# Token 0's transposes moved into the second slot, and one window projection moved ahead of two transposes of x

## The chip, the cores and the metric

One core of a Trainium2 chip runs the whole program. The time is microseconds on the device for one launch, as the median of the runs taken.

## The reference

The layer is one transformer block with adaptive layer norm on x of 8 batches, 1024 tokens and 256 features. Its modulation comes from a small product of a conditioning vector:

```python
h = layernorm(x) * (1 + ca) + sa
x = x + ga * attention(h)
h = layernorm(x) * (1 + cb) + sb
x = x + gb * ffn(h)
```

The attention has 16 heads of width 16. Token 0 is global: its query attends to all 1024 tokens (softmax over 1024), and its result replaces row 0. The other tokens are cut into eight windows of 64 tokens, one at every 128; only the tokens in a window attend, and only to their own window. The tokens between windows get the output bias alone. The feed-forward part has 1024 hidden features, binarised weights (sign times a mean magnitude) and an exact GELU.

## The kernel before, in words

The program has two stages with a block of instructions each, all five engines written out by hand and held together by semaphores. The first stage (`phase_a`) does the attention, one round for each of the 8 batches. The second (`phase_b`) does the feed-forward part in 16 units of 512 tokens. The change touches the first stage alone, and there TensorE's order and the order of two PSUM banks.

A round of batch b is a software pipeline. Batch b's windows go through softmax and mixture in four groups of heads, m = 0 to 3; batch b-1's attended rows are projected with Wo and added to x; batch b+1 is transposed, modulated and projected into keys and queries. Each engine has its own list of steps in its `iteration` function, run in order; nothing is reordered at run time. The steps that matter here, with TensorE's first:

- `scores(b, m)` (L491) multiplies queries and keys of group m. VectorE's `shift_scores` (L974) takes the row maximum and subtracts it (L986), ScalarE's `exponentials` (L853) takes the exponential (L855), and VectorE's `invert_sums` (L991; L995, L999) sums and inverts. `turn_probs(b, m)` (L511, L520) transposes the probabilities in 8 transposes, and ScalarE's `copy_turned` (L867, L874) copies them out.
- `turn_x(b + 1, .., half, c)` (L463, L469) transposes 4 tiles of the next batch into one bank; the four steps are called X00, X01, X10 and X11. ScalarE's `modulate` (L795, L804, L805) takes each out: two instructions for X00 and X01, one for X10 and X11.
- `window_out(b - 1, .., two)` (L550, L556) projects half of the last batch's attended rows: W0 and W1, 8 matmuls each. VectorE's `gate_out` (L1054, L1060) multiplies by the gate and frees the bank; GpSimd's `add_out` (L1415) adds the product to x, and SyncE stores it (`store_win`, L366).
- Token 0 has a chain of small steps through its own bank `small`. `global_exp` (L847, L850) on ScalarE takes the exponential of its 1024 scores, `global_turn` (L585, L590) transposes them, `take_turn` (L1083) copies them out on VectorE, `global_mix` (L593, L598) multiplies them with the normalised x, and `take_mix` (L1090) copies that out.

Eight kinds of product share two PSUM banks (`stage`) in turn. The tuple `RING` (L38) gives the order of the 16 uses in a round. Use n goes to bank n % 2, and a step on TensorE first waits (`ring_bank`, L451) until the earlier uses of its bank have been taken out by ScalarE or VectorE. So the order in `RING` also says who has to be done before a step may start. Before the change the uses run V0, V1, I1, X00, X01, X10, X11, W0, K0, I0: X11 has the bank of X01, W0 that of X10, K0 that of X11 and I0 that of W0.

VectorE's order in the stretch is: `shift_scores(b, 1)`, `take_context(b - 1, 1)` (L1052), `take_turn(b)`, statistics of batch b+2, `invert_sums(b, 1)`, `gate_out(b - 1, 0)`, `shift_scores(b, 2)`, `take_mix(b)`. ScalarE's is: values, the exponential of group 0, values, `global_exp`, `take_inverse` (L839), `copy_turned(b, 0)`, X00, X01, the exponential of group 1, X10, X11, `copy_turned(b, 1)`, the keys K0.

Of the kernel before, what the change touches and what calls it, by code (L numbers as in the profile page):

```python
# [22 lines left out]
F = 1024  # L23
# [11 lines left out]

RING = ("V0", "V1", "I1", "X00", "X01", "X10", "X11", "W0", "K0", "I0", "Q0", "G", "F", "K1", "W1", "Q1")  # L38
RING_FIRST = ("X00", "X01", "X10", "X11", "K0", "Q0", "K1", "Q1", "G")
RING_LAG = {"V0": 0, "V1": 0, "I0": 0, "F": 0, "I1": -1, "W0": -1, "W1": -1}  # L40
RING_BEFORE = 22
# [2 lines left out]
def positive(value):  # L44

    return not isinstance(value, int) or value > 0


def known_below(value, limit):

    return not isinstance(value, int) or value < limit


def known_from(value, limit):
    return not isinstance(value, int) or value >= limit
# [12 lines left out]
def ring_uses(it):  # L68

    if it < 0:  # L70
        return list(RING_FIRST)
    uses = [n for n in RING if 0 <= it + RING_LAG.get(n, 1) < NB]
    return uses + ["A2"] if it == NB - 1 else uses


def ring_use(name, b):
# [3 lines left out]
    if isinstance(it, int):  # L80
        n = sum(len(ring_uses(k)) for k in range(-1, it)) + ring_uses(it).index(name)
        return n + 1, n % 2, n // 2 + 1
    n = RING.index(name)
    return (RING_BEFORE + len(RING) * (it - 1) + n + 1, n % 2,
            RING_BEFORE // 2 + len(RING) // 2 * (it - 1) + n // 2 + 1)

# [62 lines left out]
def phase_a(nc, psum, ident, modt, neg_half, x_pair, h_full, first, ffn, x1_stored, x_in_loaded,  # L149
            x, wq, bq, wk, bk, wv, bv, wo, bo, w1, w1t, b1, w2t, b2, ct, wmod, wkt, ident_in, hmask_in, gates, x1):  # L150
    with ExitStack() as ctx:
# [169 lines left out]
        def pair(b, m):  # L321

            return SLOTS * b + m

        def small_use(b, k):

            return 4 * b + k
# [112 lines left out]
        def _(pe):  # L440
# [10 lines left out]
            def ring_bank(name, b):  # L451

                n, bank, nth = ring_use(name, b)
                if positive(nth - 1):
                    pe.wait_ge(stage_free[bank], nth - 1)
                return stage[bank]

            def taken(name, b):

                n, bank, nth = ring_use(name, b)  # L460
                pe.wait_ge(stage_free[bank], nth)
# [19 lines left out]
            def project_v(b, two):  # L481

                bank = ring_bank(f"V{two}", b)
                for p in (2 * two, 2 * two + 1):
                    tok = slice(p * P, (p + 1) * P)
                    done = exact(bank[:, (p % 2) * E:(p % 2 + 1) * E],
                                 [(h_hi[:, e, tok], h_lo[:, e, tok]) for e in range(EC)],
                                 [(w_hi[:, WV, e, :], w_lo[:, WV, e, :]) for e in range(EC)])
                done.then_inc(stage_full, 1)

            def scores(b, m):  # L491

                n, c = pair(b, m), m // 2
                if m % 2 == 0:

                    if isinstance(b, int) and b == 0:
                        taken(f"K{c}", b)
                    taken(f"Q{c}", b)
                if positive(n):
                    pe.wait_ge(shifted, n)  # L500
                for p in range(4):
                    for j2 in range(2):
                        rows = slice(32 * (2 * (m % 2) + j2), 32 * (2 * (m % 2) + j2) + 32)
                        for par in range(2):
                            tok = slice(p * P + par * WIN, p * P + (par + 1) * WIN)
                            done = nc.tensor.matmul(score[j2][64 * par:64 * par + 64, p * P:(p + 1) * P],  # L506
                                                    q_full[rows, c, tok], k_split[rows, c, :, tok],
                                                    start=True, stop=True)
                done.then_inc(score_full, 1)

            def turn_probs(b, m):  # L511

                n = pair(b, m)
                pe.wait_ge(exp_done, n + 1)
                if positive(n):
                    pe.wait_ge(turned_copied, n)
                for j2 in range(2):
                    for p in range(4):
                        at = j2 * 512 + p * P
                        done = nc.tensor.transpose(turned[j2][:, p * P:(p + 1) * P], prob[:, m % 2, at:at + P],  # L520
                                                   ident[:])
                    done.then_inc(turned_full, 1)
# [27 lines left out]
            def window_out(b, par, two):  # L550

                bank = ring_bank(f"W{two}", b)
                pe.wait_ge(ctx_done, 2 * b + 2)
                for p in (2 * two, 2 * two + 1):
                    for c in range(EC):
                        done = nc.tensor.matmul(bank[:, (p % 2) * E:(p % 2 + 1) * E],  # L556
                                                ctx_full[:, par, c, p * P:(p + 1) * P], w_o[:, c, :],
                                                start=c == 0, stop=c == EC - 1)
                done.then_inc(stage_full, 1)
# [25 lines left out]
            def global_turn(b):  # L585

                pe.wait_ge(g_exp_done, b + 1)
                pe.wait_ge(small_free, small_use(b, HOP_BACK))
                for u in range(2):
                    done = nc.tensor.transpose(small[:, u * P:(u + 1) * P], g_score[:, u * P:(u + 1) * P], ident[:])  # L590
                done.then_inc(small_full, 1)

            def global_mix(b, par):  # L593

                pe.wait_ge(small_free, small_use(b, TURN))
                for u in range(2):
                    for t in range(QUARTERS):
                        done = nc.tensor.matmul(small[PAD * t:PAD * (t + 1), E:2 * E],  # L598
                                                g_prob_t[:, u, PAD * t:PAD * (t + 1)], x_n[:, par, 2 * t + u, :],
                                                start=u == 0, stop=u == 1)  # L600
                done.then_inc(small_full, 1)
# [66 lines left out]
            def global_totals():  # L668

                pe.wait_ge(g_taken, G_SPREAD)  # L670
                nc.tensor.matmul(small[:, 0:NB * H], ones[:], g_spread[:].rearrange("p b h -> p (b h)"),
                                 start=True, stop=True).then_inc(g_product, 1)
# [26 lines left out]
            def iteration(b, par):  # L699
                cur, prev, nxt = known_below(b, NB), known_from(b, 1), known_below(b, NB - 1)  # L700
                last = isinstance(b, int) and b == NB - 1

                if prev:
                    turn_probs(b - 1, 3)
                if cur:
                    project_v(b, 0)
                    project_v(b, 1)
                    scores(b, 1)
                if prev:
                    turn_inverse(b - 1, 1)  # L710
                    mix(b - 1, 1, 1 - par)
                if isinstance(b, int) and b == NB:
                    global_out()
                if cur:
                    global_turn(b)

                if cur:
                    turn_probs(b, 0)
                if nxt:
                    turn_x(b + 1, 1 - par, 0, 0)  # L720
                    turn_x(b + 1, 1 - par, 0, 1)
                if cur:
                    scores(b, 2)
                    global_mix(b, par)
                if nxt:
                    turn_x(b + 1, 1 - par, 1, 0)
                    turn_x(b + 1, 1 - par, 1, 1)
                if prev:
                    window_out(b - 1, 1 - par, 0)
                if cur:  # L730
                    turn_probs(b, 1)
                if nxt:
                    project(b + 1, "K0", WK, 0)
                if cur:
                    turn_inverse(b, 0)
                    scores(b, 3)
                if nxt:
                    project(b + 1, "Q0", WQ, 0)
                    global_scores(b + 1, 1 - par)
                if cur:  # L740
                    global_flip(b)
                    mix(b, 0, par)

                if cur:
                    turn_probs(b, 2)
                if last:
                    global_totals()
                if nxt:
                    project(b + 1, "K1", WK, 1)
                    scores(b + 1, 0)  # L750
                    global_hop(b + 1)
                if prev:
                    window_out(b - 1, 1 - par, 1)
                if nxt:
                    project(b + 1, "Q1", WQ, 1)
                    global_hop_back(b + 1)
                if last:
                    mean_w2()
                if last:
                    global_values()  # L760
# [1060 lines left out]
```

## Time and profile before

| what | value |
|---|---|
| median of 3 runs | 597.21 us (595.2, 597.21, 602.33) |
| the profiled execution | 602.16 us, of which the span is 600.3 us |
| mean granted TensorE clock of the profiled execution | 0.966 of full speed |
| TensorE busy | 524.8 us (87%) |
| VectorE busy | 442.4 us (74%) |
| ScalarE busy | 371.7 us (62%) |
| GpSimd busy | 293.9 us (49%) |

The first stage's rounds run from about 51 us to about 315 us of the span, the second stage from about 330 us to the end. Busy shares are averages over both. A busy TensorE can still be slow: its clock has two levels, 2.4 GHz (1.00 in the profile) and 1.2 GHz (0.50).

### The profile page before, as it was taken

How to read it: one execution, taken by the hardware profiler on the slowest of the kernel's cores; microseconds unless marked ns; L12 is line 12 of the kernel's file. 1: busy time of each engine (PE TensorE's matmuls, PEld its weight loads, DVE VectorE, ACT ScalarE, POOL GpSimd, SP SyncE). 2: the span in 40 equal slices, each digit the busy share in tenths (PEclk: the TensorE clock that was granted, in tenths of full speed). 3: DMA queues.
4: the chain of work that ended last, by engine and by line, in shares of the span. 5: the costliest groups of instructions: out<-in, count | busy, mean ns of one | idle time of the engine just before them, and what ended most of it. 6: DMA issues, size and time to landing. Idle time of an engine off the chain costs nothing. (4 is left out here: it accounts for less than half of the span.)

```text
span 600.3 us, 14356 instructions
## 1 busy us (share of the span) xinstructions
PE 524.8 (87%) x5104; PEld 445.2 (74%) x5104; DVE 442.4 (74%) x1057; ACT 371.7 (62%) x588; POOL 293.9 (49%) x269
## 2 busy tenths in 40 slices
PE   2596998989898989899770779999999999999997
PEld 2475776768687777777650559999999999999997
DVE  2728798878788888767942588787777887777862
ACT  2324786777767776857410776666766667777750
POOL 0500526363544444433541556666666666666642
PEclk9978999999999999999886799999999999999999
DMA  9702033342516076504123111222212222222112
GB/s 223 193 2 72 12 102 86 105 118 71 148 36 183 6 206 230 141 11 121 31 71 106 61 45 35 81 80 79 75 59 68 79 79 79 79 79 79 36 35 71
DMA packets 52192, 52.07 MB, mean 87 GB/s; under 512 B 3608, under 2 KB 51376, under 8 KB 52152
## 3 DMA queue, kind: packets, MB, share of 16 engines
q1 hardware_dynamic: 49800, 50.06, 28.6%
q10 hardware_dynamic: 2352, 1.47, 1.1%
q8 instruction: 26, 0.43, 0.3%
q14 instruction: 14, 0.11, 0.1%
HBM read 34.72 MB, written 16.79 MB: 86 GB/s over the span
## 5 line engine op out<-in xcount | busy, mean ns | idle before, releaser
L1602 PE MATMUL bank<-signs,act_hi 128*128 128x256 f32 x512 | 124.1, 281 | 0.5 <-DVE act_lo L1700 0.4
L1602 PE MATMUL bank<-signs,act_lo 128*128 128x256 f32 x512 | 124.0, 281 | 0.0
L1643 ACT ACTIVATE bank<-bank,ffn_small 128x512 f32<-128x512 f32 x128 | 95.1, 754 | 38.3 <-PE bank L1590 38.3
L1590 PE MATMUL bank<-f_h_hi,signs 128*128 128x512 f32 x256 | 105.1, 410 | 6.1 <-POOL f_h_lo L1743 3.5
L1700 DVE TENSOR_TENSOR act_lo<-bank,act_hi 128x512 fp32r<-128x512 f32 x128 | 86.8, 690 | 30.8 <-ACT bank L1643 28.6
L1590 PE MATMUL bank<-f_h_lo,signs 128*128 128x512 f32 x256 | 102.1, 399 | 0.0
L1602 PEld LDWEIGHTS bank<-signs,act_hi 128*128 128x128 f32 x512 | 96.5, 189 | 3.8 <-DVE act_lo L1700 1.2
L1602 PEld LDWEIGHTS bank<-signs,act_lo 128*128 128x128 f32 x512 | 96.6, 189 | 2.5
L1641 ACT ACTIVATE act_hi<-bank,ffn_small 128x512 fp32r<-128x512 f32 x64 | 50.2, 784 | 34.9 <-PE bank L1590 34.9
L1766 POOL TENSOR_TENSOR y<-y,y_tmp 128x256 f32<-128x256 f32 x64 | 47.3, 739 | 33.9 <-DVE y_tmp L1709 33.9
L1698 DVE CAST act_hi<-bank 128x512 fp32r<-128x512 f32 x64 | 43.8, 684 | 24.7 <-ACT bank L1643 24.7
L1590 PEld LDWEIGHTS bank<-f_h_hi,signs 128*128 128x128 f32 x256 | 48.8, 191 | 15.4 <-issue 5.7
L874 ACT COPY prob_t<-bank 128x512 f32<-128x512 f32 x64 | 34.6, 590 | 36.7 <-PE bank L520 36.7
L995 DVE TENSOR_REDUCE row_sum<-prob 128x16 f32<-128x1024 f32 x32 | 39.0, 1219 | 24.4 <-ACT prob L855 24.3
L1590 PEld LDWEIGHTS bank<-f_h_lo,signs 128*128 128x128 f32 x256 | 49.1, 192 | 8.3
L1372 POOL TENSOR_TENSOR rstd<-var_eps,neg_half 128x4 f32<-128x4 f32 x16 | 16.5, 1034 | 75.6 <-DVE var_eps L1022 75.6
L1759 POOL TENSOR_TENSOR y<-x_pair,out_bias 128x1024 f32<-128x1024 f32 x16 | 38.4, 2401 | 25.8 <-DMA out<-y 25.6
L1390 POOL TENSOR_TENSOR h_lo<-h_full,h_hi 128x512 fp32r<-128x512 f32 x16 | 20.7, 1297 | 54.8 <-ACT h_full L805 54.3
L1743 POOL TENSOR_TENSOR f_h_lo<-f_h_new,f_h_hi 128x512 fp32r<-128x512 f32 x32 | 41.3, 1291 | 9.7 <-ACT f_h_hi L1630 9.6
L1629 ACT ACTIVATE f_h_new<-bank,f_mod_now 128x512 f32<-128x512 f32 x32 | 24.8, 776 | 32.2 <-PE bank L1577 32.2
L986 DVE TENSOR_TENSOR prob<-bank,row_max 128x512 f32<-128x512 f32 x64 | 41.2, 686 | 2.7
L506 PE MATMUL bank<-k_split,q_full 32*64 32x128 f32 x1024 | 36.2, 279 | 6.8 <-DVE prob L986 6.7
(175 smaller groups left out, 1167.2 us busy)
## 6 DMA issues: line engine op xcount, KB each, us to landing
x_pair<-x_between SPq DMA_DIRECT2D x16, 512.0 KB, 3.9
out<-y SPq DMA_DIRECT2D x15, 512.0 KB, 2.9
x_pair<-in_x SPq DMA_DIRECT2D x24, 256.0 KB, 3.9
x_win<-in_x SPq DMA_DIRECT2D x16, 256.0 KB, 4.0
x_between<-x_win SPq DMA_DIRECT2D x16, 256.0 KB
x_rest<-in_x SPq DMA_DIRECT2D x8, 256.0 KB
x_between<-x_rest SPq DMA_DIRECT2D x8, 256.0 KB
f_gate_now<-gates_between SPq DMA_DIRECT2D x16, 128.0 KB, 3.7
```

The costliest lines, as they stand in the source:

```text
L506: done = nc.tensor.matmul(score[j2][64 * par:64 * par + 64, p * P:(p + 1) * P], q_full[rows, c, tok], k_split[rows, c, :, tok], start=True ...
L986: done = nc.vector.tensor_tensor(prob[:, m % 2, j2 * 512:(j2 + 1) * 512].rearrange("q (s k) -> q s k", k=WIN), rows[j2], row_max[:, j2, :] ...
L995: nc.vector.reduce_sum(row_sum[:, c, m % 2, :], prob[:, m % 2, :].rearrange("q (s k) -> q s k", k=WIN), AX).then_inc(dve_step, 1)
L1590: done = nc.tensor.matmul(hidden[f % 4][:], w1_sign[:, e, f * P:(f + 1) * P], h[:, par, e, :], start=e == 0 and h is h_hi, stop=e == EC - ...
L1602: done = nc.tensor.matmul(result[t % 2][:, 0:E], a[:, par, f, t * P:(t + 1) * P], w2_sign[:, f, :], start=f == 0 and a is act_hi, stop=f = ...
L1641: nc.scalar.activation(act_hi[:, par, f, :], bank, ACT.Gelu, scale=alpha1[:, f:f + 1], bias=bias1[:, f:f + 1])
L1643: nc.scalar.activation(bank, bank, ACT.Gelu, scale=alpha1[:, f:f + 1], bias=bias1[:, f:f + 1]).then_inc(gelu_done, 1)
L1698: nc.vector.tensor_copy(act_hi[:, par, f, :], bank).then_inc(f_step, 1)
L1700: nc.vector.tensor_tensor(act_lo[:, par, f, :], bank, act_hi[:, par, f, :].bitcast(F32), ALU.subtract).then_inc(act_lo_ready, 1)
L1743: nc.gpsimd.tensor_tensor(h_lo[:, par, c, :], h_new[:, c, :], h_hi[:, par, c, :].bitcast(F32), ALU.subtract).then_inc(f_h_lo_ready, 1)
L1759: nc.gpsimd.tensor_tensor(y[:, par, :, :], x_in[:, par, :, :], out_bias[:].unsqueeze(1).broadcast_to([P, TT, E]), ALU.add).then_inc(y_star ...
L1766: nc.gpsimd.tensor_tensor(y[:, par, t, :], y[:, par, t, :], y_tmp[:, t % 2, :], ALU.add).then_inc(y_ready, 1)
```

## The change

In a round, TensorE's `global_turn(b)` moves from before `turn_probs(b, 0)` to behind X00 and X01. `window_out(b - 1, .., 0)` moves from behind X10 and X11 to before them. `global_mix(b)` moves from before X10 and X11 to behind them. In `RING`, W0 moves from behind X11 to behind X01, as TensorE's order asks for. The uses are then V0, V1, I1, X00, X01, W0, X10, X11, K0, I0, and with them the banks change: W0 has the bank of X00, X10 that of X01, X11 that of W0, K0 that of X10 and I0 that of X11. No instruction is added or removed, no other engine's order changes, and no transfer is touched.

```diff
-RING = ("V0", "V1", "I1", "X00", "X01", "X10", "X11", "W0", "K0", "I0", "Q0", "G", "F", "K1", "W1", "Q1")
+RING = ("V0", "V1", "I1", "X00", "X01", "W0", "X10", "X11", "K0", "I0", "Q0", "G", "F", "K1", "W1", "Q1")
...
                 if isinstance(b, int) and b == NB:
                     global_out()
-                if cur:
-                    global_turn(b)
 
                 if cur:
                     turn_probs(b, 0)
...
                 if cur:
+                    global_turn(b)
                     scores(b, 2)
-                    global_mix(b, par)
+                if prev:
+                    window_out(b - 1, 1 - par, 0)
                 if nxt:
                     turn_x(b + 1, 1 - par, 1, 0)
                     turn_x(b + 1, 1 - par, 1, 1)
-                if prev:
-                    window_out(b - 1, 1 - par, 0)
+                if cur:
+                    global_mix(b, par)
                 if cur:
                     turn_probs(b, 1)
```

## Rows read from the trace of the kernel before

**Rows 1.** The page, first part: busy time, share of the span, instructions.

```profile
PE 524.8 (87%) x5104; PEld 445.2 (74%) x5104; DVE 442.4 (74%) x1057; ACT 371.7 (62%) x588; POOL 293.9 (49%) x269
```

**Rows 2.** Windows, rounds 1 and 6: width, busy by engine, clock, DMA share, GB/s.

```profile
80.50:112.57 32.07, 29.29 (x419) 23.47 (x419) 27.71 (x65) 24.68 (x45) 15.18 (x13) 1.00 0.34 88
...
240.21:271.86 31.65, 29.35 (x420) 23.44 (x419) 22.51 (x42) 21.56 (x38) 13.29 (x11) 1.00 0.29 72
```

**Rows 3.** Waits of TensorE, rounds 1 to 6: sum in us, times, longest.

```profile
PE bank L556 <- ACT h_full L805: 5.7, 6, 1.0
PE bank L590 <- ACT g_score L850: 4.8, 6, 0.9
PE bank L506 <- DVE prob L986: 4.3, 6, 0.9
```

**Rows 4.** Timeline of TensorE, round 2: start, duration, step, [idle before, releaser].

```profile
120.02 0.43 PE L590 MATMUL bank<-ident,g_score 128*128 128x128 f32 x2 [0.82 <-ACT g_score L850]
120.28 1.04 PE L520 MATMUL bank<-ident,prob 128*128 128x128 f32 x8
121.16 1.04 PE L469 MATMUL bank<-ident,x_n 128*128 128x128 f32 x8
122.12 1.10 PE L506 MATMUL bank<-k_split,q_full 32*64 32x128 f32 x32
123.16 1.07 PE L598 MATMUL bank<-x_n,g_prob_t 128*32 128x256 f32 x16
125.07 0.66 PE L469 MATMUL bank<-ident,x_n 128*128 128x128 f32 x4 [0.25 <-ACT h_full L805]
126.68 1.99 PE L556 MATMUL bank<-w_o,ctx_full 128*128 128x256 f32 x8 [0.95 <-ACT h_full L805]
128.51 1.04 PE L520 MATMUL bank<-ident,prob 128*128 128x128 f32 x8
...
132.07 1.10 PE L506 MATMUL bank<-k_split,q_full 32*64 32x128 f32 x32 [0.69 <-DVE prob L986]
```

**Rows 5.** Timeline of ScalarE, round 2.

```profile
119.91 0.58 ACT L839 COPY inv_t<-bank 128x512 f32<-128x512 f32 x1
120.92 1.07 ACT L874 COPY prob_t<-bank 128x512 f32<-128x512 f32 x2 [0.43 <-PE bank L520]
122.23 0.78 ACT L804 ACTIVATE h_hi<-bank,mod_now 128x512 fp32r<-128x512 f32 x1 [0.23 <-PE bank L469]
...
124.90 1.06 ACT L855 ACTIVATE prob<-prob 128x1024 f32<-128x1024 f32 x1
```

**Rows 6.** Timeline of VectorE, round 2.

```profile
120.54 1.29 DVE L986 TENSOR_TENSOR prob<-bank,row_max 128x512 f32<-128x512 f32 x2
...
125.99 1.22 DVE L995 TENSOR_REDUCE row_sum<-prob 128x16 f32<-128x1024 f32 x1 [0.88 <-ACT prob L855]
127.25 0.25 DVE L999 RECIPROCAL row_inv<-row_sum 128x16 f32<-128x16 f32 x1
128.71 0.69 DVE L1060 TENSOR_TENSOR attn_tmp<-bank,gate_now 128x512 f32<-128x512 f32 x1 [1.21 <-PE bank L556]
```

**Rows 7.** Timeline of TensorE, round 0 (first four) and round 7.

```profile
58.77 0.47 PE L590 MATMUL bank<-ident,g_score 128*128 128x128 f32 x2 [1.78 <-ACT g_score L850]
59.04 1.90 PE L520 MATMUL bank<-ident,prob 128*128 128x128 f32 x8
60.73 1.88 PE L469 MATMUL bank<-ident,x_n 128*128 128x128 f32 x8
62.55 1.10 PE L506 MATMUL bank<-k_split,q_full 32*64 32x128 f32 x32
...
288.93 1.10 PE L506 MATMUL bank<-k_split,q_full 32*64 32x128 f32 x32 [1.22 <-DVE prob L986]
```

**Rows 8.** Windows, columns as in rows 2: the two stretches behind those waits.

```profile
59.00:60.00 1.00, 1.00 (x7) 1.00 (x6) 0.97 (x2) 0.00 (x0) 0.00 (x0) 0.52 0.79 218
...
291.00:292.00 1.00, 1.00 (x46) 0.83 (x35) 1.00 (x1) 0.77 (x1) 1.00 (x1) 0.57 0.09 16
```

## The prediction

> **What bounds the kernel now.** I read the page first. TensorE is the busiest engine over the span [rows 1], but that is an average over two stages, and the change touches the first alone. So I cut the first stage into its rounds with the windows view. Rounds 1 to 6 are alike: six rounds between the two shown, each about 32 us, with TensorE busy for 29.3 us of it and at full clock throughout [rows 2]. TensorE is the bound there, and what a change of order can win is its idle time. The view of waits gives that for the six rounds: 5.7 us before W0, 4.8 us before `global_turn` and 4.3 us before the scores of group 3, 14.8 us in all [rows 3]. Then I read one round step by step on three engines [rows 4, 5, 6]. In TensorE's rows the reader is to see four short waits between 119 and 132 us: 0.82, 0.25, 0.95 and 0.69 us, 2.71 us together [rows 4]. In ScalarE's, that it waits for TensorE only twice, for 0.43 and 0.23 us [rows 5]. In VectorE's, that the gating of W0 is the last link of a chain that hangs on ScalarE's exponential of group 1 [rows 6]. The clock comes last: in rounds 0 and 7 a longer wait of TensorE is followed by half clock [rows 7, 8].
>
> **The change, part by part, in round 2.** Nothing is added or removed, so every term is a wait that goes or comes. I walk TensorE's list with the old durations, taking start-to-start distances where the next step follows at once.
>
> *`global_turn` behind X01.* It waited 0.82 us for `global_exp`. `turn_probs(b, 0)` needs only the earlier exponential of group 0, so it starts when TensorE has finished the mixture, at 120.02 - 0.82 = 119.20. It takes 0.88 (121.16 - 120.28), to 120.08; X00 and X01 take 0.96 (122.12 - 121.16), to 121.04; `global_turn` takes 0.26 (120.28 - 120.02), to 121.30, with its exponential long done [rows 4]. On VectorE `take_turn` now waits on a later step, with statistics, sums and gating queued behind it. But VectorE comes to it only after the subtraction and `take_context`, some 0.6 us after 121.8 [rows 6], and the transposes are done by then, so I cost this at nothing. If that cover went, every later step of VectorE would slip with it.
>
> *The scores of group 2* come next and need VectorE's subtraction for group 1, which ends at 120.54 + 1.29 = 121.83 [rows 6]. That chain does not depend on the moved step, so TensorE waits about 0.5 us here: 121.85 to 122.89 (1.04, from 123.16 - 122.12). Of the 0.82 us, 0.27 us is left as gain.
>
> *W0 ahead of X10.* It needs the bank of X00. ScalarE's copy of the inverse starts at 119.91 and the copies of `turn_probs` can follow at about 120.40, the first half of the transposes being ready 0.64 us after their start (120.92 - 120.28), at 119.84. They end 1.08 us later at 121.48, and the four modulations take 2.67 us (124.90 - 122.23), half of that for X00: its bank is free at 122.8 without the 0.23 us gap in front of the modulations, or 123.05 with it [rows 5]. I take 122.9, so W0 starts as soon as the scores are done. It takes 1.83 us (128.51 - 126.68), to 124.75; X10 takes half of 0.96, to 125.23, and its bank, X01's, is free by 124.4 [rows 4, 5].
>
> *X11 behind W0's bank.* This is the step that decides. X11 now needs the bank of W0, which `gate_out` frees, and VectorE does `gate_out` behind `invert_sums(b, 1)`, which waits for the exponential of group 1. In the old order that wait delayed only the gating. ScalarE reaches that exponential at 121.48 + 2.67 = 124.15, or 124.38 with the gap, and needs 1.06 us: 125.21 to 125.44. VectorE, free since 125.99 - 0.88 = 125.11, starts the sums 0.03 us later; sums and reciprocals take 1.51 us (127.25 + 0.25 - 125.99) and the gating 0.69 us [rows 5, 6]. The bank is free at 127.45 to 127.67; I take 127.5. So TensorE stands still from 125.23 to 127.5, about 2.3 us, longer than any wait that it had in this round. Queued behind X11 on TensorE are `global_mix`, `turn_probs(b, 1)` and K0; ScalarE's X11 and `copy_turned(b, 1)` wait for them. X11 then takes 0.48 and `global_mix` about 1.0 (its row has 1.07 with the drain), and `turn_probs(b, 1)` starts at 129.0 where it started at 128.51 [rows 4].
>
> *The scores of group 3* waited 0.69 us for VectorE's subtraction of group 2 [rows 4]. The gating in front of it is now done at 127.5, where it started at 128.71 for want of W0 [rows 6], so that wait goes. The moved `global_mix` is in time for `take_mix`, which stands behind that subtraction. The round is 0.5 - 0.69, about -0.2 us. The bounds are -2.7 us (X11 without a wait) and 0 (the gap before the modulations stays and delays X11 by 0.2 us).
>
> *GpSimd, SyncE and transfers.* `add_out` of W0 comes some 1.9 us earlier (126.8 for 128.71, [rows 6]); the stores and loads hang on steps at the end of the round. Their lists are unchanged; I cost them at nothing in either direction.
>
> *The clock.* The one wait of 1.78 us in round 0 was followed by a stretch at 0.52, that is 1.2 GHz, and the one of 1.22 us in round 7 by one at 0.57, most of it at 1.2 GHz. Waits up to 0.95 us in rounds 1 to 6 left the clock at 1.00 [rows 2, 3, 7, 8]. A wait of 2.3 us is nearest to the 1.78 us row and above it. What a fall costs: the sixteen transposes of `turn_probs`, X00 and X01 took 62.55 - 59.04 = 3.51 us at half clock and 122.12 - 120.28 = 1.84 us at full, 1.67 us more [rows 4, 7]. The stretch behind X11 (transposes, `global_mix`, K0) is all TensorE's own path, so nothing hides it. Part of the slow stretch can lie on the wait itself; I take 1.5 us per fall and five falls in the six rounds, bounds none and six at 1.67.
>
> The Trainium skill (TensorE: Matmul & The Clock Gate, section Why this matters for your kernels) warns of idle gaps between bursts only when they are longer than this one; by that rule the clock would stay and the time would be that of the first rival below. The trace does not agree: it has falls behind shorter waits.
>
> *Rounds 0 and 7.* Round 0 has no W0, so X11 doesn't wait for it. The 1.78 us before `global_turn` goes, but the scores of group 2 then wait for the subtraction, and that wait can bring the same fall of the clock. The bounds are 0 and -(1.78 + 1.67) = -3.4 us; I take -1. Round 7 has no x to transpose, and its scores of group 2 and 3 wait for VectorE as before: 0.
>
> **The sum:** 6 x (-0.2) - 1 + 5 x 1.5 = +5.3 us. Against the profiled execution, 602.16 us with a span of 600.3 us, that is 607.5 us; this execution lies 5 us above the median of 597.21 us and near the slowest of the three runs, so on the median I predict 602.5 us. A difference under 2%, about 12 us, is what a measurement of this kernel can't tell from none.
>
> **Rivals.**
> *The wait without the clock.* X11 waits as worked out, but the clock falls in no round or in one or two. For it: W0, 1.83 us without a pause, stands just before the wait, and four of the old waits close together left the clock alone. Against it: rows 7 and 8. The time: 597.2 - 2.2 = 595 us, up to 598 with two falls. Chance 0.29.
> *The waits really go.* X11 finds its bank free, so all 14.8 us of [rows 3] and round 0's part are won: 597.2 - 14.8 - 1 = 581 us. It needs the gating 2.3 us earlier, hence an exponential before the modulations, and ScalarE's order isn't changed. Chance 0.04.
> *The clock falls twice in a round.* The 0.5 us before the scores of group 2 and the 2.3 us before X11 lie close together; if each has its own slow stretch, or if a slow stretch lasts over the next step too, a round loses 2 x 1.67 us: 597.2 - 2.2 + 6 x 3.34 = 615 us. It decides beyond (12 + 2.2) / 1.67 = 8.5 falls in the six rounds. Against it: waits of 0.8 and 0.95 us alone were never followed by a fall [rows 2, 3]. Chance 0.08.
> *It does nothing.* The wait for X11 is about 1.7 us, as long as those it replaces after the 0.5 us is counted, and nothing falls: 597 us. Chance 0.07.
>
> **How the numbers follow.** The forecast, a new wait before X11 that eats the old ones and mostly brings the clock down, has the other 0.52, from 599 us (three falls and the gain in full) to 607 us (six falls at 1.67 us, 597.2 - 2.2 + 10, with 2 us for the spread of the median). The range takes in the first and last rivals: 593 to 608 us. Outside are the two rivals at the ends, 0.12, and some 0.06 for sizes. Faster by over 2% is the second rival, 0.04; slower by over 2% is the third, 0.08; the rest, 0.88, is within.
>
> **What would show it.** Right: in rounds 1 to 6 of the changed kernel no wait before `global_turn` (L590), some 0.5 us before the scores of group 2 (L506, released by L986), over 2 us before the second `turn_x` of half 1 (L469), released by VectorE's gating (L1060), and none before the scores of group 3; in the windows, half clock in most rounds behind X11; rounds of about 33.3 us. Wrong: X11 starts within a microsecond of X10 (then VectorE's chain is shorter than I worked out), or the wait is there and the rounds' clock is 1.00 (then the time is near 595 us).

## The result and the profile after

The changed kernel takes 606.36 us (median of 4 runs, 605.46 to 609.18) against 597.25 us of the kernel before beside it. The ratio is 1.0136, with a 95% interval of 1.0093 to 1.0179: slower by 1.4%. That is less than 2% and yet clear of no change, so the prediction's remark that a difference under 2% can't be told from none was too cautious. Its profiled execution took 606.24 us, span 604.3 us, clock 0.960.

First the rounds, in the windows view (width, busy by engine, clock, DMA share, GB/s), rounds 1 to 6 of the changed kernel; they answer to [rows 2].

```profile
75.84:109.87 34.03, 31.08 (x419) 24.55 (x419) 27.05 (x65) 24.82 (x45) 15.12 (x13) 0.95 0.33 83
109.87:143.73 33.86, 30.97 (x419) 24.61 (x419) 26.84 (x63) 23.74 (x42) 15.55 (x14) 0.95 0.38 99
143.73:177.65 33.92, 30.97 (x419) 24.74 (x419) 26.89 (x63) 23.75 (x42) 15.51 (x14) 0.95 0.37 97
177.65:209.93 32.28, 29.39 (x419) 23.43 (x419) 26.85 (x63) 23.65 (x42) 15.55 (x14) 1.00 0.39 102
209.93:243.69 33.76, 30.96 (x419) 24.15 (x419) 26.94 (x63) 23.65 (x42) 15.54 (x14) 0.95 0.64 196
243.69:277.15 33.46, 31.03 (x419) 24.54 (x419) 22.39 (x42) 21.78 (x38) 13.30 (x11) 0.95 0.27 68
```

Five rounds are about 33.8 us at a mean clock of 0.95; the fourth kept 1.00 and took 32.28 us. Before, these six rounds ran from 80.50 to 271.86, which is 191.36 us; now they take 201.31 us, 9.95 us more. Round 0 is 1.0 us shorter (between the two `global_hop_back` 28.18 for 29.19 us), round 7 half a microsecond. The sum, 8.4 us, fits the medians' 9.1 us. The spans of the two profiled executions differ by only 4.0 us, mostly because the one of before entered round 0 3.7 us later (51.01 for 47.35 us).

The waits of TensorE in the same rounds (sum in us, times, longest) answer to [rows 3]:

```profile
PE bank L469 <- DVE attn_tmp L1060: 13.0, 6, 2.3
PE bank L506 <- DVE prob L986: 3.4, 6, 0.9
```

The 14.8 us of before have become 16.4 us, most of it in one place. TensorE's timeline of round 2 (start, duration, step, idle before and releaser) answers to [rows 4]:

```profile
116.42 1.09 PE L520 MATMUL bank<-ident,prob 128*128 128x128 f32 x8
117.36 1.15 PE L469 MATMUL bank<-ident,x_n 128*128 128x128 f32 x8
118.34 0.38 PE L590 MATMUL bank<-ident,g_score 128*128 128x128 f32 x2
119.28 1.10 PE L506 MATMUL bank<-k_split,q_full 32*64 32x128 f32 x32 [0.56 <-DVE prob L986]
120.31 1.99 PE L556 MATMUL bank<-w_o,ctx_full 128*128 128x256 f32 x8
122.14 0.60 PE L469 MATMUL bank<-ident,x_n 128*128 128x128 f32 x4
125.00 0.65 PE L469 MATMUL bank<-ident,x_n 128*128 128x128 f32 x4 [2.26 <-DVE attn_tmp L1060]
125.59 1.38 PE L598 MATMUL bank<-x_n,g_prob_t 128*32 128x256 f32 x16
126.89 1.97 PE L520 MATMUL bank<-ident,prob 128*128 128x128 f32 x8
...
131.02 1.10 PE L506 MATMUL bank<-k_split,q_full 32*64 32x128 f32 x32
```

`global_turn` (L590) waits for nothing, the scores of group 2 wait 0.56 us, W0 (L556) follows without a wait, X11 waits 2.26 us for the gating, and the scores of group 3 at 131.02 wait no longer. The eight transposes behind X11 last 1.97 us where they lasted 1.04. The windows behind X11 in that round say why: half clock. In round 4 (the last row), the clock stayed.

```profile
126.00:127.00 1.00, 1.00 (x15) 0.24 (x6) 0.87 (x3) 0.47 (x1) 0.79 (x1) 0.61 0.39 96
127.00:128.00 1.00, 1.00 (x5) 1.00 (x6) 0.89 (x2) 0.00 (x0) 0.00 (x0) 0.50 0.04 6
128.00:129.00 1.00, 1.00 (x6) 0.99 (x5) 0.00 (x0) 0.69 (x2) 0.94 (x2) 0.50 0.00 0
...
194.00:195.00 1.00, 1.00 (x15) 0.64 (x7) 0.95 (x2) 0.25 (x1) 0.46 (x1) 1.00 0.35 79
```

### The profile page after: what moved, and what is told of

Read it like the earlier page. It is cut to its first block and busy times, and to the rows that moved or that the text cites. A ratio compares the mean times of both kernels' runs of the same rounds, so it can differ in the third digit from the quotient of the medians.

```text
span 604.3 us, 14352 instructions
## 1 busy us (share of the span) xinstructions
PE 527.1 (87%) x5104; PEld 445.5 (74%) x5104; DVE 443.6 (73%) x1057; ACT 372.2 (62%) x588; POOL 294.0 (49%) x269
```

## The experiments

The theory: X11's new wait for W0's bank is the loss, mostly through the clock that falls behind it; moving `global_turn` by itself is a gain. The first rival: token 0's steps, now later, hold up VectorE. The second: the wait makes the loss and the clock is a bystander. Ratios are to runs of the kernel before on the same chip.

**One part alone: `global_turn` moved, everything else as before.**

```diff
-                if cur:
-                    global_turn(b)
...
                 if cur:
+                    global_turn(b)
                     scores(b, 2)
                     global_mix(b, par)
```

> One part of the change alone, on the kernel before: global_turn behind X01; W0, global_mix and the order of the banks stay as before. Theory (X11's wait for W0's bank and the clock that falls behind it are the whole loss; moving global_turn is a gain): no wait before X11 for VectorE, TensorE waits about 0.5 us before the scores of group 2 and about 1.1 us before W0, turn_probs of group 1 starts some 0.7 us earlier in a round, the clock stays at 1.00 in rounds 1 to 6; 6 x 0.7 + 1 us less than before, about 592 us. Rival (the loss comes from token 0's steps, which now hold up VectorE at take_turn): slower than before, 600 us or more, with VectorE waiting before L1087.

Measured: 593.1 us, ratio 0.9871 (0.9821 to 0.9921). Rounds 1 to 6 take 31.1 to 31.5 us at full clock. The waits of TensorE in them:

```profile
PE bank L506 <- DVE prob L985: 7.7, 12, 0.9
PE bank L556 <- ACT h_full L804: 4.2, 6, 0.8
```

There is no wait for `global_exp` and none before X11, and VectorE doesn't wait at `take_turn`. The first rival falls: this half of the change is a gain of 1.3%, and the loss needs the other half.

**The other part alone: W0 ahead of X10 and X11, with its place in `RING`.**

```diff
-RING = ("V0", "V1", "I1", "X00", "X01", "X10", "X11", "W0", ...
+RING = ("V0", "V1", "I1", "X00", "X01", "W0", "X10", "X11", ...
...
                     global_mix(b, par)
+                if prev:
+                    window_out(b - 1, 1 - par, 0)
                 if nxt:
                     turn_x(b + 1, 1 - par, 1, 0)
                     turn_x(b + 1, 1 - par, 1, 1)
-                if prev:
-                    window_out(b - 1, 1 - par, 0)
```

> The other part alone, on the kernel before: W0 ahead of X10 and X11 in TensorE's list and in the order of the banks; global_turn and global_mix stay where they were, so global_mix is ahead of W0. Theory: X11 waits for the gating (L1060) for about 1.7 us in rounds 1 to 6, half a microsecond less than in the changed kernel because global_mix is done before it; the wait before W0 and the one before the scores of group 3 go. Without falls of the clock a round is 0.4 us shorter, 595 us; with four or five falls at 1.5 us, 601 to 603 us. Rival (token 0's steps make the loss): as before, 597 us, with the clock at 1.00.

Measured: 596.07 us, ratio 0.9966 (0.9927 to 1.0005). The waits of rounds 1 to 6:

```profile
PE bank L469 <- DVE attn_tmp L1060: 8.5, 6, 1.6
PE bank L590 <- ACT g_score L850: 4.9, 6, 0.9
```

X11 does wait, 1.2 to 1.6 us each time, and in the profiled execution the clock stayed at 1.00 in all six rounds (31.2 to 31.9 us). So the wait for W0's bank comes with this half, as the theory said; at this length it is paid for by the waits that it replaces, and it brought no fall there. That execution was the fastest of ten (593.48 us; three are near 600.5 us, with a mean clock of 0.959 for 0.973), so falls in the others are not excluded. With `global_turn` and `global_mix` moved as well the wait grows to 1.9 us and more: each half by itself is no loss, and together they are one.

**VectorE's order changed: the gating ahead of the sums, on the changed kernel.**

```diff
+                if prev and cur:
+                    gate_out(b - 1, 1 - par, 0)
                 if cur:
                     invert_sums(b, 1)
-                if prev and cur:
-                    gate_out(b - 1, 1 - par, 0)
```

> The changed kernel with one swap in VectorE's list: gate_out of W0 ahead of invert_sums of group 1, so that X11's bank no longer hangs on ScalarE's exponential of group 1. Theory: VectorE gates W0 as soon as it is projected, X11 waits about 0.6 us instead of 2.3, no clock falls in rounds 1 to 6, a round is some 1.8 us shorter than in the kernel before; about 585 us. Rival (the wait before X11 only stands where another limit, ScalarE or token 0's steps, would hold TensorE anyway): the wait moves to turn_probs of group 1 or to the scores of group 3, and the time stays at 597 us or more.

Measured: 591.17 us, ratio 0.986 (0.9813 to 0.9908), rounds of 30.3 to 30.9 us at full clock. X11's wait is down from 13.0 to 4.3 us in the six rounds:

```profile
PE bank L469 <- DVE attn_tmp L1060: 4.3, 6, 0.9
PE bank L506 <- DVE prob L986: 3.4, 6, 0.8
```

The place of the loss is shown: one swap on VectorE takes 2.7% off the changed kernel, and the time did not go into another wait. The gain is smaller than expected (585 us). X11 waited 0.8 to 0.9 us for 0.6 in four of the rounds, and VectorE was late again; its rows of one round:

```profile
149.34 0.96 DVE L1020 TENSOR_SCALAR neg_mean<-mean_var 128x4 f32<-128x4 f32 x1
150.22 0.15 DVE L1022 TENSOR_TENSOR var_eps<-var_eps,mean_var 128x4 f32<-128x4 f32 x1
150.29 0.68 DVE L1060 TENSOR_TENSOR attn_tmp<-bank,gate_now 128x512 f32<-128x512 f32 x1
```

An instruction on four numbers per partition takes 0.96 us here, with the gating queued behind it.

**The wait filled with work, on the changed kernel**, between X10 and X11, in a bank that is free there; nothing uses the products.

```diff
+            def fill(par):
+                for k in range(9):
+                    nc.tensor.matmul(mixed[:, 0:E], ctx_full[:, par, 0, 0:P], w_o[:, 0, :], start=True, stop=True)
...
                     turn_x(b + 1, 1 - par, 1, 0)
+                if prev and nxt:
+                    fill(1 - par)
+                if nxt:
                     turn_x(b + 1, 1 - par, 1, 1)
```

> The changed kernel with nine extra matmuls between X10 and X11, of W0's shape, into a bank that is free there and overwritten later; about 2.1 us of work that is used for nothing, inside the wait of 2.26 us before X11. Theory (the fall of the clock, not the wait, makes most of the loss): X11 starts as late as in the changed kernel, but the clock stays at 1.00 in rounds 1 to 6 and each of those rounds is like the changed kernel's round 4, 32.3 us; about 598 us. Rival (the loss is the wait itself and the clock is a bystander): 606 us as in the changed kernel.

Measured: 610.43 us, ratio 1.0159 (1.0109 to 1.0209). I had the size wrong: one such call runs as two matmuls.

```profile
227.72 0.60 PE L469 MATMUL bank<-ident,x_n 128*128 128x128 f32 x4
228.16 4.05 PE L564 MATMUL bank<-w_o,ctx_full 128*128 128x256 f32 x18
232.05 0.60 PE L469 MATMUL bank<-ident,x_n 128*128 128x128 f32 x4
```

So 4.05 us of work stood where 2.26 us was free, and X11 started 4.33 us behind X10 (227.72 to 232.05) for 2.86, about 1.5 us late. The total decides nothing. The rounds already say something: four of the six, with 4.05 us of useless work at full clock, took 33.6 to 33.7 us, where the changed kernel's with 2.26 us of waiting and a fall took 33.8.

**The same with four calls for nine.**

> The run before with four extra matmul calls for nine: a call of this shape ran as two matmuls, so nine took 4.05 us, 1.8 us more than the wait that they were to fill; four take about 1.8 us and lie inside it. Theory (the fall of the clock makes most of the loss): X11 starts as late as in the changed kernel, the clock stays at 1.00 in rounds 1 to 6, and each is about 32.3 us, like the changed kernel's round 4; the time is that of the kernel before within 0.5%. Rival (the wait alone makes the loss): 1.3% over the kernel before, like the changed kernel, with rounds of 33.8 us.

Measured: 601.02 us, ratio 1.0033 (0.999 to 1.0075). TensorE's rows around X11, and rounds 2 and 3 in the windows view:

```profile
186.20 0.60 PE L469 MATMUL bank<-ident,x_n 128*128 128x128 f32 x4
186.64 1.89 PE L564 MATMUL bank<-w_o,ctx_full 128*128 128x256 f32 x8
189.07 0.66 PE L469 MATMUL bank<-ident,x_n 128*128 128x128 f32 x4 [0.54 <-DVE attn_tmp L1068]
189.65 1.07 PE L603 MATMUL bank<-x_n,g_prob_t 128*32 128x256 f32 x16
190.66 1.09 PE L520 MATMUL bank<-ident,prob 128*128 128x128 f32 x8
```

```profile
105.59:137.92 32.33, 31.16 (x427) 24.85 (x426) 26.86 (x65) 23.68 (x42) 15.57 (x13) 1.00 0.40 104
137.92:170.31 32.39, 31.16 (x428) 24.85 (x427) 26.91 (x65) 23.67 (x42) 15.55 (x13) 1.00 0.39 101
```

X11 starts 2.87 us after X10 (186.20 to 189.07), as in the changed kernel (122.14 to 125.00), and still waits for VectorE at the end, so nothing came earlier; the eight transposes behind it are back at 1.09 us, and the clock is 1.00 in all six rounds. The two windows begin at W1, which is earlier in the round than where those of the other kernels begin. Counted from the same step as there, rounds 1 to 6 take 32.46, 32.32, 32.39, 32.32, 32.23 and 31.87 us. Work that is good for nothing took 1.0% off the changed kernel's ratio. The second rival falls: of the 1.36% about 1.0 is the clock. The rounds say the same: their sum is 193.59 us for 201.31 in the changed kernel, and only 2.2 us, some 0.4 us a round, more than the 191.36 of before. That is left for the wait itself against those that it replaced.

**The last two instructions of the statistics moved behind the gating, on the changed kernel.**

```diff
                 if after:
-                    statistics(b + 2, 0)
+                    statistics_head(b + 2, 0)
...
                 if prev and cur:
                     gate_out(b - 1, 1 - par, 0)
+                if after:
+                    statistics_tail(b + 2, 0)
```

Here `statistics_tail` is L1020 and L1022 with the wait in front of them.

> The changed kernel with the last two small instructions of the statistics of batch b+2 (L1020, L1022) moved behind the sums and the gating in VectorE's list. Theory (L1020 cannot start beside GpSimd's h_lo (L1390): in rounds 1 to 4 it ended when h_lo did, which made the step of prediction 0.4 us too short): the sums start as soon as the exponential of group 1 is done, the wait before X11 shrinks from 2.26 to about 1.85 us, and a round without a fall is 0.4 us shorter, 31.9 us. If the clock still falls in five rounds, 1.0% over the kernel before; if the shorter wait no longer brings it down, 0.3% under. Rival (VectorE's late start has another cause, such as more work in front): the wait stays at 2.26 us.

Measured: 602.44 us, ratio 1.006 (1.0021 to 1.0099). VectorE's rows of round 4, where L996, L1070 and L1030 are the sums, the gating and the moved instruction:

```profile
187.88 1.22 DVE L996 TENSOR_REDUCE row_sum<-prob 128x16 f32<-128x1024 f32 x1 [0.59 <-ACT prob L855]
189.13 0.25 DVE L1000 RECIPROCAL row_inv<-row_sum 128x16 f32<-128x16 f32 x1
189.33 0.69 DVE L1070 TENSOR_TENSOR attn_tmp<-bank,gate_now 128x512 f32<-128x512 f32 x1
189.94 0.16 DVE L1030 TENSOR_SCALAR neg_mean<-mean_var 128x4 f32<-128x4 f32 x1
```

VectorE now waits for the exponential, as the prediction had it, and the moved instruction takes 0.16 us once GpSimd is idle. X11's wait is 1.90 to 1.96 us in rounds 2 to 6 (1.67 in round 1). In the profiled execution, the slowest of ten, the clock fell in rounds 2, 3, 4 and 6 (33.5 to 33.6 us) and not in rounds 1 and 5. Those two took 32.08 and 31.86 us, 0.4 us less than the same rounds of the filled version (32.46 and 32.23 us), which had no fall either. The total lies between the two numbers expected: there was one fall fewer than in the changed kernel, but they did not go.

**Both: the gating between the two parts of the statistics.**

```diff
                 if after:
-                    statistics(b + 2, 0)
+                    statistics_head(b + 2, 0)
+                if prev and cur:
+                    gate_out(b - 1, 1 - par, 0)
+                if after:
+                    statistics_tail(b + 2, 0)
                 if last:
                     mean_w1()
                 if cur:
                     invert_sums(b, 1)
-                if prev and cur:
-                    gate_out(b - 1, 1 - par, 0)
```

> The changed kernel with gate_out of W0 in VectorE's list between the aggregation of the statistics and their last two small instructions, so that it waits neither for the exponential of group 1 nor for GpSimd's h_lo. Theory: X11 waits about 0.4 us (0.82 with the gating behind the statistics as a whole), rounds of 30.4 us for 30.87, 2.0% under the kernel before. Rival (VectorE's subtraction of group 2 is the next limit): the wait before X11 shrinks, the one before the scores of group 3 comes back, and the rounds stay at 30.8 us, 1.4% under.

Measured: 592.58 us, ratio 0.9898 (0.9816 to 0.9981). X11's wait fell to 2.4 us in six rounds and rounds 2 to 6 to 30.3 to 30.5 us, as the theory said; round 1 took 30.89. But the total missed (2.0% under expected): in round 7 the gating now stood in front of `mean_w1`, and TensorE waited 3.46 us there before the inverse (1.51 us in the run with the plain swap). From the start of round 7 to the second stage it took 63.26 us for 57.66, at a mean clock of 0.78 for 0.84; the longer wait is 2.0 of these 5.6 us, and the rest was not traced to a step.

**The sums of group 0 moved too**, on top of the last one.

```diff
-                if cur:
-                    invert_sums(b, 0)
-
                 if cur:
                     shift_scores(b, 1)
...
                     take_turn(b, par)
+                    invert_sums(b, 0)
```

> The kernel of the run before this one, with invert_sums of group 0 moved behind take_turn in VectorE's list, so that the subtraction of group 1 comes 1.5 us earlier. Theory: the wait of 0.55 us before the scores of group 2 goes; W0 then waits some 0.2 us for ScalarE's X00; rounds 0.3 us shorter, 30.1 us, 2.3% under the kernel before. Rival (ScalarE's chain from the values to X00 and the exponential of group 1 is the limit there): the same time, the wait moving to W0 or to X11.

Measured: 593.26 us, ratio 0.989 (0.9796 to 0.9983). The wait before the scores of group 2 went and W0 waited 0.41 us for ScalarE: rounds of 30.2 to 30.7 us, about as before this edit. The rival was right, ScalarE's chain is the next limit.

**Round 7 back in the changed kernel's order**, on top of that.

```diff
-                if prev and cur:
+                if prev and cur and not last:
                     gate_out(b - 1, 1 - par, 0)
...
                     invert_sums(b, 1)
+                if last:
+                    gate_out(b - 1, 1 - par, 0)
```

> The kernel of the run before (gating between the two parts of the statistics, sums of group 0 behind take_turn), with round 7 in the changed kernel's order: there the gating stands behind mean_w1 and the sums again, because in round 7 VectorE waited 0.44 us for W0 in front of 2.3 us of other work, and TensorE waited 3.8 us before I0. Theory: rounds 1 to 6 stay at 30.4 us, the wait before I0 in round 7 falls to about 1 us, and the time is 2.0 to 2.5% under the kernel before. Rival (round 7 is bound by VectorE's list as a whole, whose length is the same): 1.1% under, as the run before.

Measured: 589.59 us, ratio 0.9865 (0.9821 to 0.9909). The wait before I0 fell from 3.8 to 2.6 us, not to 1, and the gain is 1.4% where the theory had 2.0 to 2.5. This version and the one with the plain swap (0.986) beat both kernels and can't be told apart. Nor can they be told from `global_turn` moved alone (0.9871): by the totals, the move of W0 isn't shown to win anything even with VectorE's order mended. By the rounds it does, 30.2 to 30.9 us for 31.1 to 31.5.

## Why the prediction was right, point by point

- *X11 behind W0's bank.* Right in place: 2.3 us predicted, 2.26 us measured in round 2, released by the gating. The swap on VectorE shows the cause. That the size fits so well is in part luck. Counted from the start of `turn_probs(b, 0)`, the prediction had TensorE stand still from 6.03 to 8.30 us, and it did so from 6.32 to 8.58: X10 ended 0.3 us later than worked out, and so did the gating.
- *The other waits.* Right: `global_turn` no wait, the scores of group 2 about 0.5 us (0.56), W0 none, the scores of group 3 none.
- *The clock.* Right: five falls in six rounds were taken and five came. The number was a choice between none and six, so that it fits exactly is luck. The rounds with a fall average 33.81 us and the same rounds before 31.89 us, 1.92 more; round 4 without a fall is 0.38 more than before. So a fall cost 1.54 us, 1.5 predicted. The filled wait shows that it is the clock. It fell behind waits of 1.9 to 2.3 us. The rule quoted from the Trainium skill (TensorE: Matmul & The Clock Gate, section Why this matters for your kernels) that would have kept the clock did not hold here. One of the prediction's two witnesses was weaker than it said: the wait of 1.22 us in round 7 did not stand by itself, for TensorE had stood still 1.03 us in front of the step before it:

```profile
287.09 0.63 PE L547 MATMUL bank<-ident,inv_wide 128*128 128x128 f32 x4 [1.03 <-POOL inv_wide L1381]
```

- *A round without a fall* was the term that was mis-sized: -0.2 us predicted, +0.38 us measured, in six rounds 3.5 of the 3.9 us between 602.5 and 606.36. I had VectorE free for the sums at 125.11, as in the old round, ahead of the exponential. It was not. In the changed kernel's round 4, ScalarE's exponential, VectorE's rows and GpSimd's:

```profile
189.08 1.09 ACT L855 ACTIVATE prob<-prob 128x1024 f32<-128x1024 f32 x1
```

```profile
189.66 0.94 DVE L1020 TENSOR_SCALAR neg_mean<-mean_var 128x4 f32<-128x4 f32 x1
190.52 0.15 DVE L1022 TENSOR_TENSOR var_eps<-var_eps,mean_var 128x4 f32<-128x4 f32 x1
190.59 1.21 DVE L995 TENSOR_REDUCE row_sum<-prob 128x16 f32<-128x1024 f32 x1
```

```profile
187.97 2.61 POOL L1390 TENSOR_TENSOR h_lo<-h_full,h_hi 128x512 fp32r<-128x512 f32 x2 [6.50 <-ACT h_full L805]
```

GpSimd's two subtractions end at 190.58 and the small instruction at 190.60; the exponential was done at 189.08 + 1.09 = 190.17. In round 4 of the kernel before, the same small instruction fell across the end of the first subtraction and took 0.29 us:

```profile
188.68 0.29 DVE L1020 TENSOR_SCALAR neg_mean<-mean_var 128x4 f32<-128x4 f32 x1
```

```profile
187.66 2.61 POOL L1390 TENSOR_TENSOR h_lo<-h_full,h_hi 128x512 fp32r<-128x512 f32 x2 [7.20 <-ACT h_full L805]
```

Moving those instructions gave the 0.4 us back. The prediction costed GpSimd "at nothing in either direction", and that is what failed: X00 came earlier, so `h_lo` started earlier and its second half lay across VectorE's next small step.

On TensorE the miss of 0.58 us can be followed. X11 starts 8.58 us behind `turn_probs(b, 0)` in rounds 2 and 4 and not 8.30: of VectorE's 0.4 us, about 0.1 was won back elsewhere in the chain to the gating. X11 itself takes 0.59 us (125.00 to 125.59) and not 0.48. And the old stretch, 9.31 us in round 2, holds a wait of 0.25 us before X11 that the trace shows in no other round; in round 4 it took 9.15. That makes 0.28 + 0.11 + 0.16 = 0.55 us. The prediction's own rule, that every term is a wait that goes or comes, would have warned: 0.5 and 2.3 us for 2.71 is +0.1, not -0.2. The working lost the difference in the steps' durations: in the kernel before, X10 and X11 take 0.66 us each ([rows 4] leaves out X10's row), and it had 0.48 for each.

- *Rounds 0 and 7.* -1 and 0 us predicted, -1.0 and -0.5 us measured. The -1 was picked between 0 and -3.4, so its fit says little.
- *The rivals.* No fall: not here, but it is what the half with W0 alone did in its profiled execution; its median was 596 us where the rival had 595. Waits that really go: the swap shows that it takes VectorE's order. Two falls in a round: in none. That round 4 alone kept its clock at a wait of 2.26 us, while round 6, and rounds of the experiment with the statistics moved, lost it at 1.90, stays open; the length of the wait by itself doesn't decide.

## What to carry to other kernels

When buffers are shared in turn, moving a step also moves who must free its buffer: before a product is put ahead in a ring, read what stands in front of its consumer on that consumer's engine, because all of it becomes part of the next user's wait. A wait that trades evenly against those it replaces can still lose if it gathers them in one place and TensorE's clock falls behind it; useless matmuls in the wait are a quick test of that. An engine that is off the path matters as soon as its work changes its time of day.

## What the runs showed that I had not expected

VectorE's `TENSOR_SCALAR` on 128x4 (L1020) took 0.16 to 0.17 us beside an idle GpSimd and up to 1.2 us beside GpSimd's `h_lo`, ending within 0.04 us of the end of one of its two instructions. The Trainium skill (SBUF — State Buffer, section SBUF: two separate sides) says that GpSimd and certain VectorE instructions share a pair of ports which one holds for its whole instruction while the other is blocked; the rows agree, in that the small instruction ends when `h_lo` does.
